# Graph attention on one core: high and low value products summed in PSUM, and heads alternating between PSUM halves

## What was changed

The values of a head are stored with all high halves first (two branches), then all low halves. The mask product of a key tile becomes two matmuls of 66 columns with the same mask as weights, both added to the same 66 PSUM columns, so that high and low are summed there. The adjacency product still has 66 columns (high and low of the second branch, now read with a stride); its high half is added to the second branch's columns and its low half goes to 33 columns of its own. A query tile needs 99 columns, four tiles share a bank, and one head fills four banks; even and odd heads use different halves of PSUM.

VectorE no longer reads out bank by bank. The combine of head h-1 moves from behind group 3 of head h to ahead of it, and reads PSUM itself: one sum over two elements for the second branch, one multiply for each branch, then add, reciprocal and multiply as before.

```diff
-    NB = 8
-    QB = NT // NB
+    HALF = 4
+    QB = NT // HALF
...
+        psum = ctx.enter_context(nc.psum_tensor("bank", [P, 8, 512], F32))
+        bank = [psum[:, i, :] for i in range(8)]
+        accs = [psum[:, HALF * f:HALF * (f + 1), :].rearrange("p k (q n) -> p (k q) n", q=QB) for f in range(2)]
...
-        values = vparts[:].rearrange("p b t (a l c) -> p b a l t c", a=2, l=2)
+        values = vparts[:].rearrange("p b t (l a c) -> p b a l t c", a=2, l=2)
+        vlow = vparts[:].rearrange("p b t (l a c) -> p b t l a c", a=2, l=2)
...
-            dve.sem_inc(evac_done, NB)
+            dve.sem_inc(evac_done, 2)
...
-            def evacuate(h, b):
...
             def combine(h, tiles):
...
-                dve.wait_ge(evac_done, NB + h * NB + tiles.stop // QB)
-                dve.tensor_tensor(part, part, uvals[:, tiles, h, :].unsqueeze(3).to_broadcast([P, count, 2, C]), ALU.mult
-                                  ).then_inc(comb_mul, 1)
+                if tiles.stop < NT:
+                    dve.wait_ge(bank_full, h + 1)
+                else:
+                    dve.wait_ge(mask_free, (h + 1) * UG)
+                acc = accs[h % 2][:, tiles]
+                dve.tensor_reduce(part[:, :, 1, :], acc[:, :, C:3 * C].rearrange("p t (l c) -> p t c l", l=2),
+                                  AX_X, ALU.add).then_inc(low_added, 1)
+                dve.tensor_tensor(part[:, :, 0, :], acc[:, :, 0:C],
+                                  uvals[:, tiles, h, 0].unsqueeze(2).to_broadcast([P, count, C]), ALU.mult
+                                  ).then_inc(evac_done, 1)
+                dve.wait_ge(low_added, n)
+                dve.tensor_tensor(part[:, :, 1, :], part[:, :, 1, :],
+                                  uvals[:, tiles, h, 1].unsqueeze(2).to_broadcast([P, count, C]), ALU.mult).then_inc(comb_mul, 1)
...
+                    if h and g == 3:
+                        combine(h - 1, slice(0, NT))
                     own_masks(h, g)
...
-                    if h and g >= 2:
-                        for b in (4 * g - 8, 4 * g - 7):
-                            evacuate(h - 1, b)
                     adjacency(h, g)
-                    if h and g >= 2:
-                        for b in (4 * g - 6, 4 * g - 5):
-                            evacuate(h - 1, b)
...
-                if h:
-                    combine(h - 1, slice(0, NT))
...
-                        for b in range(NB):
-                            if g == 0:
-                                pe.wait_ge(evac_done, head * NB + (b + 1))
...
+                            pe.wait_ge(evac_done, head + 1)
+                        settled(pe)
+                        for q in range(NT):
+                            tile = slice(q * P, (q + 1) * P)
+                            acc = accs[j % 2][:, q]
+                            for key in range(g * JG, (g + 1) * JG):
+                                for half in range(2):
+                                    pe.matmul(acc[:, 0:2 * C], masks[:, j % SLOTS, key, tile],
+                                              vparts[:, j % 2, key, 2 * C * half:2 * C * (half + 1)],
+                                              start=key == 0 and q % QB == 0 and half == 0, stop=False, skip_group_check=True)
+
+                                ins = pe.matmul(acc[:, C:3 * C], adjT8[:, key, tile], vlow[:, j % 2, key, :, 1, :],
+                                                start=False, stop=key == NT - 1, skip_group_check=True)
```

More of the change, by code:

```diff
@@ L73, in gat_block_kernel @@
     ACT_OF = [[3, 3, 3, 2], [3, 3, 3, 3]]
-    assert N % (4 * P) == 0 and NT == 16 and H % BODY == 0 and NT == NB * QB
+    assert N % (4 * P) == 0 and NT == 16 and H % BODY == 0 and NT == HALF * QB
     def act_tiles(h, g):
@@ L185, in gat_block_kernel @@
         outs = s1flat[:, 0:4 * D].rearrange("p (b n) -> p b n", b=4)
-        bank = [ctx.enter_context(nc.psum_tensor(f"bank{i}", [P, 512], F32)) for i in range(8)]
+        psum = ctx.enter_context(nc.psum_tensor("bank", [P, 8, 512], F32))
+        bank = [psum[:, i, :] for i in range(8)]
+        accs = [psum[:, HALF * f:HALF * (f + 1), :].rearrange("p k (q n) -> p (k q) n", q=QB) for f in range(2)]
         bank16 = [b[:].bitcast(F16).rearrange("p (t n) -> p t n", t=8) for b in bank]
@@ L223, in gat_block_kernel @@
             "staged mask_free act_masks masks_made masks_ready")
-        bank_full, evac_done, comb_mul, comb_add, rden_done, r_free, gate, x1_loaded, hid_high, hid_low = sems(
-            "bank_full evac_done comb_mul comb_add rden_done r_free gate x1_loaded hid_high hid_low")
+        bank_full, evac_done, comb_mul, low_added, comb_add, rden_done, r_free, gate, x1_loaded, hid_high, hid_low = sems(
+            "bank_full evac_done comb_mul low_added comb_add rden_done r_free gate x1_loaded hid_high hid_low")
         hidp_ready, hidT_ready, zsum_ready, z_ready, e_ready, r_ready, x1_ready, cbn_done, cstats_ready, cve = sems(
@@ L855, in combine @@
                 part = sums[:, h % 2, tiles]
-                dve.wait_ge(evac_done, NB + h * NB + tiles.stop // QB)
-                dve.tensor_tensor(part, part, uvals[:, tiles, h, :].unsqueeze(3).to_broadcast([P, count, 2, C]), ALU.mult
-                                  ).then_inc(comb_mul, 1)
+                if tiles.stop < NT:
[11 more added lines that the diff above has]
+                                  uvals[:, tiles, h, 1].unsqueeze(2).to_broadcast([P, count, C]), ALU.mult).then_inc(comb_mul, 1)
                 dve.wait_ge(comb_mul, n)
+                dve.wait_ge(evac_done, 2 + n)
                 dve.tensor_tensor(comb[:, tiles], part[:, :, 0, :], part[:, :, 1, :], ALU.add).then_inc(comb_add, 1)
@@ L927, in _ @@
                     quantise_weights()
-            for b in range(NB):
-                evacuate(H - 1, b)
-                if b == NB // 2 - 1:
-                    combine(H - 1, slice(0, NT // 2))
+            combine(H - 1, slice(0, NT // 2))
             combine(H - 1, slice(NT // 2, NT))
@@ L1087, in _ @@
                             pe.wait_ge(staged, head + 1)
-                        for b in range(NB):
-                            if g == 0:
-                                pe.wait_ge(evac_done, head * NB + (b + 1))
[L1091 to L1103, removed]
+                            pe.wait_ge(evac_done, head + 1)
[10 more added lines that the diff above has]
+                                                start=False, stop=key == NT - 1, skip_group_check=True)
+                            if g == UG - 1 and q == NT // 2 - 1:
                                 ins.then_inc(bank_full, 1)
@@ L1125, in _ @@
                     if u < 2:
-                        pe.wait_ge(evac_done, H * NB + 5 + u)
+                        pe.wait_ge(evac_done, H + 2)
                     else:
@@ L1135, in _ @@
                     if u < 2:
-                        pe.wait_ge(evac_done, H * NB + 1 + u)
+                        pe.wait_ge(evac_done, H + 1)
                     else:
@@ L1148, in _ @@
                     if u < 2:
-                        pe.wait_ge(evac_done, H * NB + 7 + u)
+                        pe.wait_ge(evac_done, H + 3)
                     else:
@@ L1158, in _ @@
                     if u < 2:
-                        pe.wait_ge(evac_done, H * NB + 3 + u)
+                        pe.wait_ge(evac_done, H + 1)
                     else:
```

## The computation

```
h = relu(layernorm(x))                           # x: 2048 x 512
seq = (h @ W_seq).reshape(2048, 16, 32)          # 16 heads of 32
scores = leaky_relu(score1[:, :, None] + score2[:, None, :], 0.2)   # per head, 2048 x 2048
attn = softmax(scores + (1 - adj) * -65500)
hidden = einsum('hij,jhd->ihd', attn, seq)       # 2048 x 512
x = x + elu(hidden @ W_out + b_out)
h = relu(layernorm(x))
support = relu(quantised h @ quantised weight)   # 4-bit activations, 3-bit weights
x = x + (adj @ quantise(support)) * scale
```

## The kernel as it stood

| What | us |
|---|---|
| median of 3 runs | 643.29 |
| profiled execution: its time, its span | 644.62, 642.8 |
| TensorE matmuls busy, whole span | 572.9 (89%) |
| VectorE busy | 527.8 (82%) |
| ScalarE busy | 490.4 (76%) |
| ScalarE masks, 184 of 1993 ns | 349.6 |
| VectorE ANDs, 64 of 2288 ns | 146.4 |
| VectorE own masks, 72 of 1281 ns | 91.5 |
| first and last mask product on TensorE start at | 95.1 and 502.7 |

### Its profile

One profiled execution on the slowest core, in us unless ns is written; L12 is line 12 of the kernel. 1 busy time (PEld: TensorE's weight loads), 2 busy tenths in 40 slices (PEclk: granted clock), 3 DMA queues, 4 the chain that ended last, 5 costly groups with the idle time before them and its releaser, 6 DMA issues.

```text
span 642.8 us, 21312 instructions
## 1 busy us (share of the span) xinstructions
PE 572.9 (89%) x9526; PEld 478.6 (74%) x9526; DVE 527.8 (82%) x680; ACT 490.4 (76%) x381; POOL 84.0 (13%) x159
## 2 busy tenths in 40 slices
PE   3899959798898999799899999899798889999997
PEld 2566539687898998799899999899798544444443
DVE  4788857999999999979999999989992589995321
ACT  2889999999999999798999999988500468886000
POOL 3543020000000000000005000000000355441000
PEclk9799989899999999899999999899999889999999
DMA  8978540110110221110110110110015000000212
GB/s 298 383 295 291 188 144 12 58 69 17 54 67 4 69 75 60 67 48 23 69 43 29 69 66 5 68 47 24 2 56 210 2 0 2 2 2 1 112 68 82
DMA packets 16383, 51.14 MB, mean 80 GB/s; under 512 B 5152, under 2 KB 5408, under 8 KB 13216
## 3 DMA queue, kind: packets, MB, share of 16 engines
q1 hardware_dynamic: 15904, 49.70, 21.1%
q10 hardware_dynamic: 384, 0.00, 0.0%
HBM read 45.36 MB, written 4.33 MB: 77 GB/s over the span
## 4 chain that ended last, share of the span: by engine, by line
PE 36%; DVE 28%; ACT 27%; issue 6%; DMA 2%; POOL 1%; DVEq 0%; ACTq 0%; POOLq 0%
ACT region L529 25%; PE bank L1096 10%; PE bank L1113 8%; DVE region L835 8%; PE bank L1009 6%; DVE region L827 5%; PE bank L1100 5%; DVE sums L844 3%; DVE vparts L973 2%; DVE region L941 1%; DVE lnst L943 1%; DVE region L953 1%; PE bank L1031 1%; PE bank L1164 1%; DVE sums L857 1%
## 5 line engine op out<-in xcount | busy, mean ns | idle before, releaser
L1096 PE MATMUL bank<-vparts,region 128*128 128x132 f16 x4096 | 372.4, 223 | 41.4 <-DVE sums L844 26.4
L1096 PEld LDWEIGHTS bank<-vparts,region 128*128 128x128 fp8e4 x4096 | 367.8, 97 | 44.8 <-issue 44.8
L1100 PE MATMUL bank<-vparts,adjT 128*128 128x66 f16 x4096 | 371.7, 193 | 0.7 <-issue 0.7
L1100 PEld LDWEIGHTS bank<-vparts,adjT 128*128 128x128 fp8e4 x4096 | 366.2, 98 | 0.8 <-issue 0.8
L529 ACT ACTIVATE region<-s1row,sharps 128x2048 fp8e4<-128x2048 f32 x184 | 349.6, 1993 | 16.9 <-DMA s1row<-s_rows 13.8
L835 DVE TENSOR_TENSOR region<-region,adjT 128x2048 uint32<-128x2048 uint32 x64 | 146.4, 2288 | 10.4 <-ACT region L529 9.3
L827 DVE TENSOR_SCALAR region<-s1row,negs 128x2048 uint8<-128x2048 f32 x72 | 91.5, 1281 | 0.0
L844 DVE TENSOR_REDUCE sums<-bank 128x132 f32<-128x264 f32 x128 | 49.6, 425 | 23.2 <-PE bank L1100 23.2
L1113 PE MATMUL bank<-region,adjT 128*128 128x512 f16 x256 | 56.1, 379 | 0.0
L1113 PEld LDWEIGHTS bank<-region,adjT 128*128 128x128 fp8e4 x256 | 25.0, 98 | 30.2
L1164 PE MATMUL bank<-wout,region 128*128 128x512 f16 x192 | 46.1, 391 | 0.0
(11 more groups left out here) (139 smaller groups left out, 502.7 us busy)
## 6 DMA issues: line engine op xcount, KB each, us to landing
region<-in_adj SPq DMA_DIRECT2D x8, 2048.0 KB, 9.6
s1row<-s_rows SPq DMA_DIRECT2D x16, 1024.0 KB, 4.7
s1row<-in_x SPq DMA_DIRECT2D x4, 1024.0 KB, 7.4
region<-in_x SPq DMA_DIRECT2D x4, 1024.0 KB, 10.4
out_x<-s1row SPq DMA_DIRECT2D x16, 256.0 KB, 2.0
region<-in_L_gnn_W_seq SPq DMA_DIRECT2D x1, 1024.0 KB, 5.4
vparts<-in_L_gnn_W_out SPq DMA_DIRECT2D x1, 1024.0 KB, 11.8
vparts<-in_L_gnn_weight SPq DMA_DIRECT2D x1, 1024.0 KB, 5.1
```

Source lines behind the costliest of these rows:

```text
L1096: pe.matmul(bank[b][:, q * HC:(q + 1) * HC], masks[:, j % SLOTS, key, tile], vparts[:, j % 2, key, :], start=key == 0 and q == 0, stop=Fal ...
L1100: ins = pe.matmul(bank[b][:, q * HC + 2 * C:(q + 1) * HC], adjT8[:, key, tile], vparts[:, j % 2, key, 2 * C:HC], start=False, stop=key == ...
```

## Forecast, written ahead of the run

TensorE would set the pace, at 22.8 to 23.2 us a head. 26.4 us of waiting gone, 5 lost to the third matmul, 1 to 2 left elsewhere: about 20 gained, 623 us, 8 times in 10 between 612 and 643.

## Timing with the edit

Run time went up by 1.0%.

The changed kernel takes 651.66 us (median of 4 runs, 648.17 to 654.32) against 645.48 for the kernel before in the same comparison: a ratio of 1.0103, with a 95% interval of 1.0052 to 1.0153. It is about 1% slower. The profiled executions were 648.17 us after, the shortest of its four, and 644.62 before. Ratios leave out executions more than 1.5% longer than the shortest of their kernel; the profiled one of the last experiment, 651.43 us, is of that kind.

What follows compares the result with a forecast made beforehand.

Steps and rivals of the forecast that it cites:

- VectorE's saving: VectorE's readout and multiply in the head loop: 4.4 to 2.6 us, so a head falls from 24.1 to about 22.3.
- The price of the third matmul: TensorE's key tiles: three matmuls limited by columns, 89 to 91 ns against 88.5, at most 4 to 8 us more.
- the term for them: TensorE's idle time before its mask products: the 26.4 us of waiting for VectorE's PSUM sums would be gone.
- the estimate: Load and matmul on TensorE: about 25 ns apiece at 32 columns, so three of 66 should be limited by columns.
- The way to the other side: TensorE's loop: third load unhidden, triple about 99 ns, 43 us work against 26 waiting, near 658 us; slower 0.12.

Runs made afterwards that it cites:

- the last experiment: The changed kernel with the second mask matmul of a key tile cut from 66 to 32 columns: 644.35 us, ratio 0.9997 to the kernel before.

## Afterwards

### Why the prediction was wrong

The forecast was 623 us, with a range from 612 to 643; the kernel took 651.66. The main cause is the mask product cut in two: with it whole again, the rest of the change kept, the kernel took 622.91 us.

**VectorE's saving was right.** The forecast had VectorE's readout and multiply of a head fall from 4.4 to about 2.6 us. The new readout took 1.26 + 0.70 + 0.70 = 2.66 us, and its waits for TensorE's products rose from 23.2 to 49.6 us in all. It had not been the only engine to set the pace: of the chain of work that ended last in the head loop before, ScalarE's masks held 38.2%.

**The price of the third matmul was the step that failed.** The forecast said that three matmuls of 66 columns "should be limited by columns", 89 to 91 ns for a key tile where the old pair took 88.5, and put 5 us into its sum. A key tile measured 94.6 ns against 88.3 (799 against 571 matmuls in a window of 25 us at full clock): 6.3 ns over 4,096 key tiles, 26 us, five times the term. With the mask product whole again a key tile took 89.2 ns, so the split itself costs 5.4 ns, 22 us, and the kernel that has it takes 29 us more (651.66 against 622.91); 4 us of the rest are more idle time of TensorE. Made alone in the kernel before, the split added 5.0 ns to a key tile and 19 us to the time (664.01 against 645.03).

**The waits went, but the term for them was too large.** The forecast had 26.4 us of TensorE's waiting for VectorE's PSUM sums gone. All idle time ahead of its products fell by 19.5 us, from 42.1 to 22.6. Of the 26.4 us, 9.1 were three stops at places where every one of these kernels stops for 3.0 to 3.7 us, ahead of the fifth, ninth and thirteenth head, whatever is awaited there; only the other 17 were likely to go. That everything but the split gave 22 us (622.91 against 645.03) is near the 25 that the forecast's terms give without the third matmul, partly by luck: waits in which nothing was seen to be awaited fell from 7.9 to 4.1 us in that kernel, which nobody had forecast. That this kernel ended at the forecast 623 us is a coincidence, since the forecast had counted 5 us for a third matmul that it does not have.

**Why the estimate was low.** The forecast took about 25 ns, the spacing of 24 matmuls of 32 columns ahead of the loop, as what a load and its matmul cost at least, and so let columns decide. In the loop a load and its matmul took 31.5 ns with 66 columns, and with one of three matmuls cut from 66 to 32 columns still 30.0: the key tile fell only from 94.6 to 90.0 ns, and the kernel still took 644.35 us. What a key tile pays for there is mostly its number of loads and matmuls. A long stream is not the reason, since right after a pause of 1.27 us 24 matmuls of that kernel were already 30.0 ns apart. The matmuls ahead of the loop loaded float16 weights and were all narrow, those of the loop load fp8e4 weights; which of this makes the difference stays open.

The Trainium skill's page "TensorE: Matmul & The Clock Gate", section "Back-to-back issue gap", gives N/2.4 + 2.5 ns as the gap of an isolated warm matmul of N columns, and says that for small N this is too little in a stream of weight loads and matmuls. As an estimate by this formula the old pair would be 87.5 ns and the triple 90.0; the trace has 88.3 and 94.6, and so agrees that the formula falls short, by more where all matmuls are small. The same page of the Trainium skill, under "Wait — 56ns, not 53.3ns?", has a floor of about 25 ns between starts; the short runs before the loop show it, and the loop with the narrow matmul stays above it at 30.0.

**A smaller part lies in the addresses.** With each half of the value rows padded to start at a multiple of 16 bytes, a key tile took 92.9 instead of 94.6 ns and the kernel 645.25 us. That the two halves are added into the same PSUM columns is not the main cause: split side by side in the old layout a key tile still took 93.3 ns.

**The way to the other side was named, with too small a chance.** The forecast gave 0.12 to a slower kernel, with a third load that does not hide, a triple of 99 ns and 658 us (its terms add up to 660). The triple came a little over halfway, and that was enough, because 19.5 us of waits bought off cannot pay for 24 to 26 us of work on the engine that sets the pace.

What stays open is how the cost divides between the repeated weight load and the matmul: each matmul brought its own load in all kernels, and a load shared by both halves was not tried.

### What to carry to other kernels

Splitting a matmul at equal columns is not free on the engine that becomes the limit: here one load and matmul more, at the same 198 columns, cost about 5 ns a key tile. Price it from matmuls with the same weights and widths as the loop's, not from a run elsewhere in the kernel. Before changing a layout to free a wait, ask which engine is next and what the change adds to it; here 19.5 us of waiting was traded for about 24 us of work on the new bottleneck. And look whether a wait stands at the same places whatever it is put down to: then it may not go with its named cause. A variant that keeps the work of the old instruction and only the new order (here it leaves out the adding of high and low) tells in one run what the order is worth.

### What the runs showed of the hardware that was not expected

In the loop, with a weight load for every matmul, starts were 31.5 ns apart with 66 columns (799 in a window of 25 us), 31.0 with aligned rows (814), and still 30.0 with a third of them at 32 columns (840), though the starts of 24 such narrow matmuls ahead of the loop lay within 0.58 us.

TensorE stops for 3.0 to 3.7 us at each turn of its loop of four heads, in all six kernels. The profile puts the stop down to whatever was awaited there: to VectorE's sums before (3.06, 3.05, 3.00 us), in the changed kernel to VectorE's masks once (3.56) and to nothing twice (3.32, 3.12). TensorE's waits with no visible releaser (total us, times, longest), first before, then in the changed kernel:

```profile
PE bank L1096 <- issue: 7.2, 4, 3.0
...
PE bank L1100 <- issue: 0.7, 1, 0.7
...
PE bank L1090 <- issue: 10.5, 4, 3.3
...
PE bank L1094 <- issue: 1.3, 4, 0.5
```

The 7.9 us before hold no turn, the 11.8 after hold two, so apart from the turns these waits fell to 5.4. With the split alone they were 20.3 us and with aligned rows 19.5, 10 of it at the turns in both. The page's queue for instructions moved 81 packets before and 113 after:

```profile
q8 instruction: 113, 1.85, 1.1%
```

Whether TensorE lacked instructions in these waits was not tried.
